# Fused transformer stack: diagonal tiles and job order at the head of the scan stage, the last chunk's norm and expert choice inside the second expert stage

**Profile.** One profiled execution on the slowest core, in us unless ns is written; L12 is line 12 of the kernel. 1 busy time (PEld: TensorE's weight loads), 2 busy tenths in 40 slices (PEclk: granted clock), 3 DMA queues, 4 the chain that ended last, 5 costly groups with the idle time before them and its releaser, 6 DMA issues.

```text
span 2071.9 us, 26257 instructions
## 1 busy us (share of the span) xinstructions
PE 1865.6 (90%) x9448; PEld 1413.0 (68%) x9448; DVE 1353.3 (65%) x1828; ACT 933.4 (45%) x1769; POOL 570.6 (28%) x386
## 2 busy tenths in 40 slices
PE   5699999998779797898876999999999987999898
PEld 2488888887334353444434888888888875777787
DVE  4656656567099999989994565665676454666433
ACT  1223333333466577667552233332333326888322
POOL 1500000002177677677860000000000023555000
PEclk9899999999889999999997999999999988999999
DMA  4253223210022121122213232332221006653000
GB/s 175 88 155 103 77 86 103 62 62 26 21 66 76 57 66 62 56 66 62 69 53 92 85 104 62 100 95 71 62 74 50 1 8 140 113 115 73 31 21 21
DMA packets 86891, 150.86 MB, mean 73 GB/s; under 512 B 14376, under 2 KB 24232, under 8 KB 86248
## 3 DMA queue, kind: packets, MB, share of 16 engines
q1 hardware_dynamic: 86760, 149.17, 25.2%
HBM read 134.84 MB, written 14.29 MB: 72 GB/s over the span
## 4 chain that ended last, share of the span: by engine, by line
PE 72%; DVE 14%; issue 6%; ACT 5%; POOL 1%; SPq 1%; DMA 1%; DVEq 0%; ACTq 0%; POOLq 0%
PE psum L159 19%; PE psum L160 18%; PE psum L161 18%; DVE scan_state L1372 6%; PE psum L1225 4%; PE psum L1138 3%; PE psum L1165 1%; PE psum L1718 1%; DVE scan_state L1379 1%; PE psum L1146 1%; ACT attn_p L1850 1%; PE psum L1197 1%; PE psum L276 1%; PE psum L1697 1%; POOL scan_taps L1028 1%
## 5 line engine op out<-in xcount | busy, mean ns | idle before, releaser
L1041 POOL TENSOR_TENSOR scan_state<-scan_delta_u,scan_B_rows 128x1024 f32<-128x1024 f32 x128 | 301.8, 2367 | 171.5 <-PE psum L1225 124.0
L159 PE MATMUL psum<-xnT_hi,moe_w_hi 128*128 128x512 f32 x800 | 317.0, 396 | 4.6 <-DVE moe_w_lo L700 4.6
L160 PE MATMUL psum<-xnT_lo,moe_w_hi 128*128 128x512 f32 x800 | 315.5, 394 | 0.0
L161 PE MATMUL psum<-xnT_hi,moe_w_lo 128*128 128x512 f32 x800 | 312.9, 391 | 0.0
L1372 DVE TENSOR_TENSOR_SCAN scan_state<-psum,scan_state 128x1024 f32<-128x1024 f32 x128 | 292.2, 2283 | 3.1 <-POOL scan_state L1041 2.5
L768 DVE TENSOR_TENSOR moe_gated_up<-moe_gate_rows,psum 128x512 f32<-128x512 f32 x200 | 137.5, 688 | 239.2 <-PE psum L161 154.8
L410 POOL TENSOR_SCALAR rstd<-mean_var 128x2 f32<-128x2 f32 x48 | 10.7, 222 | 1020.0 <-DVE mean_var L444 1019.4
L724 ACT ACTIVATE moe_hidden<-psum 128x512 f32<-128x512 f32 x200 | 119.9, 600 | 377.4 <-PE psum L161 377.4
L1225 PE MATMUL psum<-scan_state,ident 128*128 128x512 f32 x512 | 255.8, 624 | 0.0
L159 PE MATMUL psum<-moe_w_hi,moe_hidden_hi 128*128 128x256 f32 x800 | 227.0, 284 | 9.1 <-DVE moe_hidden_lo L789 8.0
L161 PE MATMUL psum<-moe_w_hi,moe_hidden_lo 128*128 128x256 f32 x800 | 226.9, 284 | 0.0
(11 more groups left out here) (214 smaller groups left out, 3531.5 us busy)
## 6 DMA issues: line engine op xcount, KB each, us to landing
scan_B_rows<-scan_B SPq DMA_DIRECT2D x128, 256.0 KB, 3.1
moe_gate_rows<-gate_table SPq DMA_DIRECT2D x176, 128.0 KB, 2.9
moe_w_raw<-moe_pack SPq DMA_DIRECT2D x50, 384.0 KB, 3.8
attn_stack<-attn_rows SPq DMA_DIRECT2D x96, 128.0 KB, 5.4
moe_gate_rows<-gate_table SPq DMA_DIRECT2D x32, 224.0 KB, 3.0
ffn_w_raw<-ffn_pack SPq DMA_DIRECT2D x16, 384.0 KB, 3.7
moe_gate_rows<-gate_table SPq DMA_DIRECT2D x32, 160.0 KB, 2.7
moe_gate_rows<-gate_table SPq DMA_DIRECT2D x24, 192.0 KB, 2.9
```

Of the source, the lines that this page charges most:

```text
L159: e.matmul(out, wH, xH, start=start, stop=False)
L160: e.matmul(out, wH, xL, start=False, stop=False)
L161: return e.matmul(out, wL, xH, start=False, stop=stop)
L1041: e.tensor_tensor(self.st[q % self.NBUF][:], self.dtu[:, 2 * h:2 * h + 2, :], self.Bs[:, q % self.RING, :].unsqueeze(1).broadcast_to([P, 2 ...
```

**Old kernel.**

| what | value |
|---|---|
| median of the runs | 2075.3 us |
| profiled execution: its own time, span | 2073.7 us, 2071.9 us |
| mean granted TensorE clock | 0.955 |
| PE busy | 1865.6 us (90%) |
| DVE busy | 1353.3 us (65%) |
| ACT busy | 933.4 us (45%) |
| POOL busy | 570.6 us (28%) |
| chain that ended last, by engine | PE 72%, DVE 14%, issue 6%, ACT 5%, POOL 1% |

**Task.**

```python
x = x + 0.5 * experts(layernorm(x))   # stage 1: 16 experts, top 6, plus a shared one
x = x + scan(layernorm(x))            # stage 2
x = x + 0.5 * experts(layernorm(x))   # stage 3, same weights
# then a feed-forward, an attention, a feed-forward

# experts: scores = softmax(x @ gate_w.T); top 6, rescaled to a sum of 1
#          out = sum_e c_e * (silu(x @ w13g_e.T) * (x @ w13u_e.T)) @ w2_e.T + shared
# scan:    h, gate = split(W_in x); h = silu(causal_conv(h, 4 taps) + b)
#          ts, B, C = split(Wx h), each RMS-normed; delta = softplus(Wdt ts + bias)
#          s_t = exp(delta_t A) * s_{t-1} + delta_t B_t u_t ;  y_t = C_t . s_t + D u_t
#          out = Wout (y * silu(gate))
```

**Change tried.** GpSimd makes the diagonals in `early`, in its order after the weight preparation and ahead of the first expert stage. Chunk 0's jobs and the logarithm are reordered. In the scan's last chunk, jobs `g2` and `g3` stand at units 4 and 5; the first expert weights are loaded at unit 12 and split at units 24 and 26 of its 32. The second expert stage (`guest`) does its first `gu` ahead of the jobs `out0` and `out1`, and takes the last chunk's norm, transposes, logits, choice and gates into its steps 1 to 9; it handles chunk 3 itself from step 15.

```diff
@@ Tail: by_act is now a count of chunks
-        if slot in (0, 2) and self.by_act:
+        if slot in (0, 2) and c < self.by_act:
@@ Tail.store_gates
-        for c in range(NCH):
+        for c in chunks:
@@ Glu.behind
-        if g == 0 and c == 0 and self.handed:
-            return self.before, NCH - 1, t
+        if (g == 0 and c == 0 and self.handed) or (self.guest and j < 10):
+            return self.before, NCH - 1, j
-    PE_SLOTS = {2: 1, 3: 3}
-    ACT_SLOTS = {3: 1, 4: 3}
+    PE_SLOTS = {2: 1, 3: 3, 5: 4, 6: 5, 8: 6}
+    ACT_SLOTS = {3: 1, 4: 3, 6: 4, 7: 5, 9: 6}
@@ Glu.sync
-        if self.prev:
+        if self.guest:
+            self.before.store_gates(e, self.gates[0], range(NCH - 1))
+            self.clear(e)
+            for j in range(self.PIECES):
+                self.piece(e, j)
+        elif self.prev:
             self.clear(e)
             self.first(e)
...
+                if self.guest and j + self.PIECES == self.G * (NCH - 1):
+                    self.before.store_gates(e, self.gates[0], (NCH - 1,))
@@ Glu.tensor, lead_act, vector
+    def lead_pe(self, e):
+        self.gu(e, 0)
-        self.gu(e, 0)
+        if not self.guest:
+            self.gu(e, 0)
...
     def lead_act(self, e):
-        self.prev.freed(e)
+        if self.guest:
+            self.prev.spent(e)
+        else:
+            self.prev.freed(e)
...
+            if tt == 7 and self.guest:
+                tail.choose(e, tc, tail.bank())
@@ Scan
+    LAST = {4: ("g2", 0), 5: ("g3", 0), 23: (None, 0), 25: (None, 0)}
-    FIRST = (..., "xp0", "xp1", "ms0", "ms1", "g0", "dt0", "dt1", "g1")
+    FIRST = (..., "xp0", "ms0", "xp1", "dt0", "dt1", "ms1", "g0", "g1")
-        tail.by_act, tail.s_pw = True, Sem(k, "pw", 4, passes=NCH)
+        tail.by_act, tail.s_pw = NCH - 1, Sem(k, "pw", 4, passes=NCH)
...
+    def spent(self, e):
+        e.wait_ge(self.s_gin.sem, self.s_gin.at(4 * NCH))
+        e.wait_ge(self.s_Du.sem, self.s_Du.at(2 * NCH - 1))
+        e.wait_ge(self.s_dtu.sem, self.s_dtu.at(2 * NCH - 1))
@@ Scan.sync
+            if q == self.N - self.UNITS + 12 and self.next:
+                e.wait_ge(self.s_gin.sem, self.s_gin.at(4 * NCH))
+                self.next.first(e)
@@ Scan.pool: the loads' wait, memsets, taps and D_diag go into early()
-        for slot in (0, 2):
-            self.tail.pool(e, NCH - 1, slot)
+        if not self.next:
+            for slot in (0, 2):
+                self.tail.pool(e, NCH - 1, slot)
@@ Scan.tensor
+        if self.next:
+            self.next.lead_pe(e)
         for name in ("out0", "out1"):
             job((name, NCH - 1), self.BANK)
-        self.tail.final(self.tail.pe, e)
@@ Scan.scalar
-            if name == "g0":
+            if name == "ms1":
+                log(0, 0)
                 rows_hi(0)
-            if name == "dt1":
-                log(0, 0)
...
+            if q == self.N - 8 and self.next:
+                self.next.lead_act(e)
@@ Scan.vector
-        rows_lo(0)
         for fn in (self.lose, self.lost, self.step, self.times_u):
             fn(e, 0, 0)
+        rows_lo(0)
...
+            if q == self.N - 6 and self.next:
+                self.next.lead_dve(e)
@@ program, GpSimd
-            for p in [entry, prep] + parts:
+            entry.pool(e)
+            prep.pool(e)
+            parts[1].early(e)
+            for p in parts:
                 p.pool(e)
```

More of the change, by code:

```diff
@@ L176, in __init__ @@
         self.home = None
-        self.by_act = False
+        self.by_act = 0
         self.back = back and not entry
@@ L386, in choose, with store_gates @@
         assert n[0] == self.r_v.per, n[0]
-    def store_gates(self, e, table):
-        for c in range(NCH):
+    def store_gates(self, e, table, chunks=range(NCH)):
+        for c in chunks:
             cols = slice(c * CHUNK, (c + 1) * CHUNK)
@@ L411, in pool @@
             e.wait_ge(self.s_ve.sem, self.s_ve.at(p + 1, c))
-            if self.by_act:
+            if c < self.by_act:
                 e.tensor_tensor(k.rs[:, p, :], k.rs[:, p, :], k.half[:, 0:2], ALU.pow).then_inc(self.s_pw.sem, 1)
@@ L446, in norm @@
     def norm(self, e, c, p):
-        if self.last or self.by_act:
+        if self.last or c < self.by_act:
             return
@@ L500, in __init__ @@
         self.prev = self.next = None
-        self.handed, self.hands = handed, False
+        self.handed, self.hands, self.guest = handed, False, False
         tail.spare = True
@@ L595, in sync @@
     def sync(self, e, meanwhile=None):
-        if self.prev:
+        if self.guest:
[4 more added lines that the diff above has]
+        elif self.prev:
             self.clear(e)
             self.first(e)
-        if self.gates:
+        if self.gates and not self.guest:
             for j in range(2):
@@ L604, in sync @@
                 self.piece(e, j)
+        if self.gates:
             for j in range(self.N):
@@ L619, in pool @@
     def pool(self, e):
-        if self.handed:
+        if self.handed or self.guest:
             for slot in (0, 2):
@@ L673, in tensor @@
             tail, c, t = self.behind(j)
-            if t in self.PE_SLOTS:
+            if t in self.PE_SLOTS and (t < 5 or self.guest):
                 tail.pe(e, c, self.PE_SLOTS[t])
@@ L713, in scalar @@
         if not self.handed:
-            self.before.ready(e, NCH - 1)
+            if self.guest:
+                self.prev.freed(e)
+            else:
+                self.before.ready(e, NCH - 1)
             if not self.prev:
@@ L729, in scalar @@
             tail, c, t = self.behind(j)
-            if t in self.ACT_SLOTS:
+            if t in self.ACT_SLOTS and (t < 5 or self.guest):
                 tail.act(e, c, self.ACT_SLOTS[t])
@@ L895 @@
             30: ("rt6", -1), 31: ("g1", 1)}
-    FIRST = ("h0", "h1", "v0", "v1", "h2", "h3", "v2", "v3", "xp0", "xp1", "ms0", "ms1", "g0", "dt0", "dt1", "g1")
+    FIRST = ("h0", "h1", "v0", "v1", "h2", "h3", "v2", "v3", "xp0", "ms0", "xp1", "dt0", "dt1", "ms1", "g0", "g1")
     def __init__(self, k, tag, ins, before, tail, table):
@@ L983, in job @@
         name, ahead = self.JOBS.get(r, (None, 0))
+        if c == NCH - 1:
+            name, ahead = self.LAST.get(r, (name, ahead))
         return (name, c + ahead) if name and 0 <= c + ahead < NCH else None
@@ L1019, in sync, with early @@
             self.tail.sync(e)
-    def pool(self, e):
+    def early(self, e):
         e.wait_ge(self.s_load.sem, 16 * self.LOADS)
@@ L1032, in pool @@
                             ALU.mult).then_inc(self.s_diag.sem, 1)
+    def pool(self, e):
         def inputs(q):
@@ L1228, in tensor @@
                 job(self.job(q), self.BANK)
+        if self.next:
+            self.next.lead_pe(e)
         for name in ("out0", "out1"):
             job((name, NCH - 1), self.BANK)
-        self.tail.final(self.tail.pe, e)
+        if not self.next:
+            self.tail.final(self.tail.pe, e)
     def scalar(self, e):
@@ L1357, in scalar @@
                 rows_hi(c + 1)
-        self.tail.final(self.tail.act, e, self.next and self.next.lead_act)
+            if q == self.N - 8 and self.next:
+                self.next.lead_act(e)
+        if not self.next:
+            self.tail.final(self.tail.act, e)
     def vector(self, e):
@@ L1428, in vector @@
             add(NCH - 1, p)
-        self.tail.final(self.tail.dve, e, self.next and self.next.lead_dve)
+        if not self.next:
+            self.tail.final(self.tail.dve, e)
 class Attention:
@@ L2111, in program @@
                                  (gates, ins["ones"]), tails[n - 1], tails[n]))
+                if n == 3:
+                    parts[-1].guest = tails[n - 1].spare = True
                 if n == 1:
```

**Predicted.** TensorE standing still at both seams during other engines' chains of short steps was taken to lengthen the kernel directly. Head 12 us plus tail seam 9 (net 8 to 10) made 21 us less: 2054 us, between 2044 and 2064.

**Outcome.** The kernel now needs 1.1% less time.

The kernel after takes 2053.66 us (median of 5 runs, 2049.59 to 2058.64) against 2076.63 us before on the same chip: 23.0 us less, ratio 0.9886, 95% interval 0.9867 to 0.9904. By that interval it is about 20 to 28 us of 2076.6.

The account below looks back on a forecast made before the run.

Parts of the forecast that it names:

- The projection starts 8.7 us earlier, the diagonals cost nothing among the first experts.: Head of the scan: GpSimd's taps and D diagonals, made during the first experts, cost nothing; first projection starts 8.7 us earlier.
- The logarithm ends some 4 us earlier, gate jobs eat up 1 us, 3.5 us gained.: Head of the scan: new job order ends ScalarE's logarithm 4 us earlier; first recurrence gains some 3.5 us more.
- 36 us shrink to 18 us at the seam.: Tail seam, last gating to first down product: 36 us before, about 18 us afterwards, so 18 us leave.
- Transposes, logits and turns come back with 6 us, choice and norms with 3 us.: Payback against the tail seam's gain: TensorE's steps about 6 us, VectorE's choice and norms ahead of hidden tile about 3.
- 1 us for the split inside the last scan units.: Last scan units: the split made inside them gives back 1 us of the tail seam's gain.
- The strongest way to a slower kernel: Last scan units disturbed by early load and splits, TensorE's clock lowered by guest work in ten steps: 2078 us; no separate chance.

**Why the prediction was right, and where its terms were off.**

The prediction was 2054 us, 21 us less than the 2075.3 us known for the kernel before; 2053.66 us were measured, 23.0 us less than the 2076.63 us beside it. The main cause is the one that it named: at both ends of the scan TensorE stood still for other engines' short steps, and the change takes these out of its way. With the head's part of the change alone on the kernel before, the time from the last normalized tile to the first recurrence fell from 58.4 to 47.2 us (kernel 2067.74 us, ratio 0.9941). With the seam's part alone, the time from the last recurrence to the first hidden tile of the second experts fell from 42.3 to 22.5 us (kernel 2064.12 us, ratio 0.9931). With everything but the guest work (the last chunk's norm, transposes, logits and choice inside the expert stage), that second stretch was still 40.6 us and the scan's last chunk took 5.7 us more than before, so the gain of the seam lies in not waiting for norm and choice, not in early weights.

- **"The projection starts 8.7 us earlier, the diagonals cost nothing among the first experts."** The wait from the last tile to the projection went from 8.8 to 0.4 us, and with the diagonals moved alone the first recurrence came 7.7 us sooner. The first experts' last hidden tile stayed at 506.06 against 505.97 us. Right: 8.4 us at the projection.
- **"The logarithm ends some 4 us earlier, gate jobs eat up 1 us, 3.5 us gained."** The stretch from first projection to the logarithm's end fell by 2.6 us in the kernel after; between the kernel with the diagonals alone and the one with the head's whole part it fell from 42.7 to 38.7 us. From there to the first recurrence it took 8.3 us, against 7.6 before. What was gained beyond the projection's 8.4 us was 2.0 us in the kernel after. The head was worth 10.4 us against 12 forecast.
- **"36 us shrink to 18 us at the seam."** From the last gating to the first down product it took 17.2 us, so 18.8 us were taken out. Right to 1 us. About 2 us of them are TensorE's clock: the first tile's 12 gate and up products took 4.8 us before (granted clock 0.50 from 1127 to 1131) and 2.7 us after (granted 1.00).
- **"Transposes, logits and turns come back with 6 us, choice and norms with 3 us."** This term was too large: steps 0 to 12 of the second experts grew by 3.5 us only. The 6 us go back to durations in the seam itself, where TensorE ran at its lower level (four logit matmuls 1.90 us, granted clock 0.50 from 1118 to 1121). Inside the experts the granted clock was 1.00 (2.4 GHz) from 1103 to 1143, and the same work is half as long in the chain of the kernel after:

```profile
...
1112.99 0.44 PE psum L276 x4
...
1117.62 0.44 PE psum L276 x4
...
1126.42 0.91 PE psum L314 x4
...
1131.52 0.99 PE psum L324 x8
...
1141.11 0.44 PE psum L332 x4
...
```

  These add up to 3.2 us. The choice of experts on VectorE, from 1132.90 to 1136.53, made the hidden tile of step 8 late (its lead over before fell from 30.2 to 28.0 us), but 1.0 us of that was back one step later.
- **"1 us for the split inside the last scan units."** This term was too small: the last 31 recurrence intervals grew by 4.0 us. It has two parts. The first, 1.9 us, stood in no term: the two gate jobs moved ahead to units 4 and 5 bring four table loads of 1.28 us to ScalarE beside the chunk's logarithm, and decays come late, with 0.70 and 0.97 us of VectorE's waiting for them; with the two jobs put back to units 13 and 15, and the weights' load to unit 20, the 16 units took 60.2 us, as before the change, and not 62.1. The second, 2.1 us in one unit, is the split that was put at 1 us: on VectorE it took 0.96 us elsewhere, and 2.21 us between two recurrences here. Timelines of the kernel after, VectorE and then GpSimd:

```profile
1059.35 2.21 DVE L716 TENSOR_TENSOR moe_w_lo<-moe_w_raw,moe_w_hi 128x768 fp32r<-128x768 f32 x1
...
```

```profile
...
1058.39 2.35 POOL L1077 TENSOR_TENSOR scan_state<-scan_delta_u,scan_B_rows 128x1024 f32<-128x1024 f32 x1 [1.07 <-PE psum L1262]
...
```

  GpSimd's operation ended at 1060.74, and VectorE's split 0.82 us after it.
- **The sum.** Forecast: 12 at the head and 9 net at the seam, 21. The seam's own terms, 18 − 6 − 3 − 1, give 8; the 9 is the middle of the stated 8 to 10. Traced: 10.4 at the head, 0.6 in the units behind it, and 18.9 − 4.0 − 3.5 = 11.4 net at the seam, together 22.4. Errors of 5.5 us (too much payback) and 3 us (too little) stood against each other, and 1.6 us too much at the head against 0.8 too little at the seam: that the total came within 2 us is in part luck.
- **What can't be put down to the change.** The two traces differ by 6.3 us more in units 32 to 64, where the code is the same: in the execution before, one operation of VectorE stood still for 10.2 us (the long form), in the one after it took 2.5 (the short form). The kernel with the head alone had the long form and the one with the diagonals alone the short form, with the same code there. The stages behind the second experts, also unchanged, took 4.3 us more after. A reading of the two traces alone would have put the 6.3 us down to the change. How often each kernel meets the long form, and whether the change makes it rarer, isn't known; one execution of each is traced. Start and end aside, which vary in any case, the medians speak for a small share: their 23.0 us (20 to 28) lie near the 22.4 without it, and 28.7 with it lies outside.

The strongest way to a slower kernel, as the prediction put it, was that early load and splits disturb the scan's last units and guest work lets TensorE's clock fall, which eats both gains. The last units and the guest's steps did take 4.0 and 3.5 us, against 29 us that the two seams gave, and the clock did not fall in the guest's steps (granted 1.00, and 0.23 us for nearly every matmul of 512 columns there). It did fall for some 3 us in the scan's last chunk in two other kernels with the early gate jobs, the one with the seam's part alone and the one without the guest (granted 0.50), which cost them 1.7 us.

**What to carry to other kernels.**

At a seam between stages, count the stretch from the last product of one stage to the first of the next, list its short steps, and ask which of them the next stage needs at once; here it was three chunks of normalized tokens already at hand, and the fourth could follow in the stage's first ten steps. Price work that moves into a busy stretch by that stretch's clock, not by the one where it stood. And before a difference between two traces is put down to the change, cut both at common marks and look for steps in stretches with the same code.

**What the runs showed of the hardware.**

VectorE's subtraction of two operands in SBUF, 32 x 512, took 0.68 us for chunk 0 in the kernel before, with GpSimd at rest. Beside GpSimd's unbroken row of operations it stood still through several of them. The kernel before, low part of chunk 2, timelines of VectorE and then of GpSimd:

```profile
...
813.98 10.17 DVE L1365 TENSOR_TENSOR scan_BC<-scan_weighted,scan_BC 32x512 fp32r<-32x512 f32 x1
...
```

```profile
...
812.00 2.35 POOL L1041 TENSOR_TENSOR scan_state<-scan_delta_u,scan_B_rows 128x1024 f32<-128x1024 f32 x1
814.32 2.38 POOL L1084 TENSOR_TENSOR scan_delta<-scan_delta,scan_log 128x1024 f32<-128x1024 f32 x1
816.67 4.64 POOL L1041 TENSOR_TENSOR scan_state<-scan_delta_u,scan_B_rows 128x1024 f32<-128x1024 f32 x2
821.27 2.33 POOL L1092 TENSOR_TENSOR scan_delta_u<-scan_delta,scan_u 128x1024 f32<-128x1024 f32 x1
...
```

The kernel after for the same chunk, VectorE and then GpSimd:

```profile
...
804.54 2.46 DVE L1407 TENSOR_TENSOR scan_BC<-scan_weighted,scan_BC 32x512 fp32r<-32x512 f32 x1
...
```

```profile
...
804.05 2.41 POOL L1121 TENSOR_TENSOR scan_delta<-scan_delta,scan_log 128x1024 f32<-128x1024 f32 x1
806.40 5.13 POOL L1077 TENSOR_TENSOR scan_state<-scan_delta_u,scan_B_rows 128x1024 f32<-128x1024 f32 x2
...
```

Before, VectorE's operation ended 0.55 us after GpSimd's unbroken row (823.60). After, it got its turn as soon as the running operation ended (806.46), and the next two of GpSimd's took 5.13 us instead of 4.64. The recurrences and the product with C, which each have an operand in PSUM, keep 2.29 and 1.22 us beside the same row. In the seven traces in which VectorE does this, chunk 1 always has the long form (10.3 us), chunk 3 always the short one (2.4 to 2.5 us), and chunk 2 the long form twice and the short one five times. With the operation given to GpSimd, which took 1.26 us for it, the kernel took 2038.79 us, ratio 0.9802 to the kernel before, against 0.9886 for the change alone: moving it was worth 0.8% of the whole.

The Trainium skill says of this, in "SBUF — State Buffer", section "SBUF: two separate sides", that VectorE and GpSimd share a pair of ports under an exclusive lock, which an operation of VectorE with two SBUF inputs needs beside a GpSimd operation that reads SBUF, and that the loser blocks for the whole instruction. The short form agrees with it (2.46 us, to the end of one operation). The long form goes further: the waiting engine was passed over at four ends of operations in a row. In all 21 cases, chunks 1 to 3 of the seven traces, it was passed over where it came 0.4 to 0.6 us before the first such end, and then at the next three too, and served where it came 1.9 us before it; why is open and was not tried.
